# Post-norm decoder: layer norms by logarithm and exponential, and the first self-attention's strips three slots apart

### What is the reference?

```python
x = ln(x + L0_attn(x))          # 32 heads of 16, causal, with biases
x = ln(x + L0_xattn(x, ctx))    # 32 query heads, 8 key/value heads
x = ln(x + L0_ffn(x))           # relu^2 MLP + latent expert, times top-2 gate sum, own layer norm
x = ln(x + L1_attn(x))          # rotary, 8 key/value heads, causal
x = ln(x + L1_xattn(x, ctx, mask))
x = ln(x + L1_ffn(x))           # low-rank experts, softmax over the top 2 of 4

def ln(x, eps=1e-5):
    return (x - mean(x)) / sqrt(var(x) + eps)
```

### What was edited?

A norm's factor 1/sqrt(var + eps) was a square root on ScalarE and a reciprocal on VectorE; it becomes exp(-0.5 * ln(var + eps)), two activations on ScalarE with a semaphore between them, in all norms of the program: the six of the reference's outer `ln` and the inner one of the first feed-forward. In the first self-attention only, the steps of successive strips stand three slots apart instead of two (`self.pace`), and what follows them starts three slots later (`back_at` 23 instead of 20). With pace 2 the new expressions give the old slots (the transposes 11.6 + 2r, the value product 19.5, the copy of its result 20).

```diff
--- before.py
+++ after.py
@@ -299,14 +299,15 @@
 class Norm:
 
 
+
     def __init__(self, nc, a, eps, tiles):
         self.nc = nc
         self.stats = [a.sb(f"stats{u}", [128, 6]) for u in range(tiles)]
         self.mv = [a.sb(f"mv{u}", [128, 2]) for u in range(tiles)]
-        self.std = [a.sb(f"std{u}", [128, 1]) for u in range(tiles)]
+        self.lnv = [a.sb(f"lnv{u}", [128, 1]) for u in range(tiles)]
         self.rstd = [a.sb(f"rstd{u}", [128, 1]) for u in range(tiles)]
         self.eps = eps
-        self.var_ready, self.std_ready = a.sem("var_ready"), a.sem("std_ready")
+        self.var_ready, self.ln_ready, self.std_ready = a.sem("var_ready"), a.sem("ln_ready"), a.sem("std_ready")
 
     def statistics(self, chain, u, src):
         chain.link(self.nc.vector.bn_stats(self.stats[u][:, :], src))
@@ -315,19 +316,19 @@
 
     def root(self, act, u, count):
         act.wait_ge(self.var_ready, count)
-        self.nc.scalar.activation(self.std[u][:, :], self.mv[u][:, 1:2], ACT.Sqrt, bias=self.eps[:, 0:1]).then_inc(self.std_ready, 1)
+        self.nc.scalar.activation(self.lnv[u][:, :], self.mv[u][:, 1:2], ACT.Ln, bias=self.eps[:, 0:1]).then_inc(self.ln_ready, 1)
+        act.wait_ge(self.ln_ready, count)
+        self.nc.scalar.activation(self.rstd[u][:, :], self.lnv[u][:, :], ACT.Exp, scale=-0.5).then_inc(self.std_ready, 1)
 
     def deviation(self, dve, chain, u, dst, src, gamma, count):
 
         dve.wait_ge(self.std_ready, count)
-        chain.link(self.nc.vector.reciprocal(self.rstd[u][:, :], self.std[u][:, :]))
         chain.link(self.nc.vector.scalar_tensor_tensor(out=dst, in0=src, scalar=self.mv[u][:, 0:1], in1=gamma,
                                                        op0=ALU.subtract, op1=ALU.mult))
 
     def apply(self, dve, chain, u, dst, src, count):
 
         dve.wait_ge(self.std_ready, count)
-        chain.link(self.nc.vector.reciprocal(self.rstd[u][:, :], self.std[u][:, :]))
         return self.nc.vector.tensor_scalar(dst, src, self.mv[u][:, 0:1], self.rstd[u][:, 0:1],
                                             ALU.subtract, ALU.mult)
 
@@ -345,7 +346,8 @@
         self.x_src, self.xT_src = x_src if x_src is not None else (None, None)
         self.rounds = TILES
 
-        self.front_at, self.back_at = (0, 20) if layer == 0 else (1, 2)
+        self.front_at, self.back_at = (0, 23) if layer == 0 else (1, 2)
+        self.pace = 3 if layer == 0 else 2
         L0 = layer == 0
         NQ = D if L0 else 2 * D
         NKC = D if L0 else 2 * 128
@@ -540,7 +542,7 @@
             pe.wait_ge(s["s_add"], 4 * i + 1)
             scores(range(3, 4))
         for r in range(4):
-            yield at + 11.6 + 2 * r
+            yield at + 7.6 + (r + 2) * self.pace
             pe.wait_ge(s["n_sb"], 4 * i + r + 1)
             if not L0:
                 if r < 2:
@@ -550,7 +552,7 @@
             for t in range(4):
                 mm = pe.transpose(self.pT_bank[r][:, t * 128:(t + 1) * 128], self.sc[:, r, 2 * t:2 * t + 2, :], ident[:, :])
             mm.then_inc(s["pT_ps"], 1)
-        yield at + 19.5
+        yield at + 9 + 5.25 * self.pace
         pe.wait_ge(s["pT_sb"], 4 * i + 4)
         for t in range(4):
             for hh in range(2):
@@ -590,7 +592,7 @@
         nc.vector.memset(self.vz[:, :, :, :], 0.0).then_inc(self.setup, 1)
         nc.vector.memset(self.eps[:, :], 1e-5).then_inc(self.eps_ready, 1)
         self.chain_front = Chain(dve, self.s["chain_front"], (0 if self.layer == 0 else 4) + 4 * 2, self.pad)
-        self.chain_back = Chain(dve, self.s["chain_back"], 2, self.pad)
+        self.chain_back = Chain(dve, self.s["chain_back"], 1, self.pad)
 
     def prepare_mask(self, dve):
         nc = self.nc
@@ -667,7 +669,7 @@
             nc.vector.reciprocal(self.rs[:, r, :], self.sm[:, r, :]).then_inc(s["rs_sb"], 1)
 
         for r in range(5):
-            yield at + 8 + 2 * r
+            yield at + 8 + r * self.pace
             if r < 4:
                 mask_and_maximum(r)
             if r >= 1:
@@ -734,15 +736,15 @@
             nc.scalar.activation(self.xr[:, :], self.x[:, :], ACT.Copy).then_inc(s["xr_sb"], 1)
         for r in range(6):
             if r >= 2:
-                yield at + 8.2 + 2 * r
+                yield at + 8.2 + r * self.pace
                 act.wait_ge(s["pT_ps"], 4 * i + r - 1)
                 nc.scalar.activation(self.pT[:, r - 2, :, :].rearrange("p t c -> p (t c)"), self.pT_bank[r - 2][:, :],
                                      ACT.Copy).then_inc(s["pT_sb"], 1)
             if r < 4:
-                yield at + 9 + 2 * r
+                yield at + 9 + r * self.pace
                 act.wait_ge(s["s_sub"], 4 * i + r + 1)
                 nc.scalar.activation(self.sc[:, r, :, :], self.sc[:, r, :, :], ACT.Exp).then_inc(s["p_sb"], 1)
-        yield at + 20
+        yield at + 9.5 + 5.25 * self.pace
         act.wait_ge(s["att_ps"], i + 1)
         for b in range(2):
             last = nc.scalar.activation(self.attT[:, :, b * SP_:(b + 1) * SP_],
@@ -772,7 +774,7 @@
             ge(pool, s["y_sb"], i)
             nc.gpsimd.tensor_tensor(self.xr[:, :], self.x[:, :], self.bo[:, :], ALU.add).then_inc(s["xr_sb"], 1)
         for r in range(4):
-            yield at + 10.5 + 2 * r
+            yield at + 10.5 + r * self.pace
             pool.wait_ge(s["rs_sb"], 4 * i + r + 1)
             nc.gpsimd.tensor_tensor(self.sc[:, r, :, :], self.sc[:, r, :, :],
                                     self.rs[:, r, :].unsqueeze(2).to_broadcast([128, 8, SP_]), ALU.mult).then_inc(s["n_sb"], 1)
@@ -999,7 +1001,7 @@
                 last = nc.vector.memset(self.lg[u][:, :], NEG)
             last.then_inc(self.setup, 1)
         dve.wait_ge(self.setup, self.n_setup)
-        self.chain = Chain(dve, self.s["chain_dve"], self.T * (2 * self.NN + (3 if self.layer == 0 else 8)), self.pad)
+        self.chain = Chain(dve, self.s["chain_dve"], self.T * (self.NN + (3 if self.layer == 0 else 8)), self.pad)
 
     def vector(self, dve, i):
         nc, T, s, bank, chain, norm = self.nc, self.T, self.s, self.bank, self.chain, self.norm
```

### Where does the old version spend its time?

The page is one execution under the profiler, slowest core; times in us unless marked ns, Lnnn a source line. Parts: engine busy times, 40 slices in busy tenths (PEclk is TensorE's granted clock), DMA queues, the critical chain, the costliest instruction groups (busy, mean ns, idle before and its releaser), DMA issues. The chain is left out here.

```text
span 2574.2 us, 53837 instructions
## 1 busy us (share of the span) xinstructions
PE 2176.0 (85%) x22810; PEld 1309.8 (51%) x22810; DVE 1459.3 (57%) x2220; ACT 1176.8 (46%) x2332; POOL 141.0 (5%) x174
## 2 busy tenths in 40 slices
PE   6999999998992888888867888888539999999966
PEld 4666666666660333333335666666404555555433
DVE  4344254344343888888714444444347777777636
ACT  3343343343330788888831222222107777777721
POOL 1011011011000000000000000000000000000000
PEclk9999999999995999999988999998759999999986
DMA  7545445455425233333260000000162333333120
GB/s 271 180 140 180 159 162 176 140 176 177 125 103 112 56 89 74 84 74 84 52 212 9 18 19 18 18 18 10 24 115 49 73 72 73 73 71 66 38 85 29
DMA packets 149736, 238.29 MB, mean 93 GB/s; under 512 B 77480, under 2 KB 91544, under 8 KB 149496
## 3 DMA queue, kind: packets, MB, share of 16 engines
q1 hardware_dynamic: 149496, 234.86, 33.6%
HBM read 151.56 MB, written 79.07 MB: 90 GB/s over the span
## 5 line engine op out<-in xcount | busy, mean ns | idle before, releaser
L1567 DVE TENSOR_REDUCE xa_mxp<-xa_mps 128x2 f32<-128x1000 f32 (+1 forms) x704 | 785.8, 1147 | 223.7 <-PE xa_mps L1409 174.5
L1526 ACT ACTIVATE xa_p<-xa_sps 128x448 f32<-128x448 f32 (+1 forms) x1536 | 751.1, 541 | 323.5 <-PE xa_sps L1462 311.1
L1462 PE MATMUL xa_sps<-xa_qst,xa_kst 50*128 50x224 f16 (+2 forms) x3072 | 358.6, 264 | 68.3 <-ACT xa_p L1526 66.2
L1409 PE MATMUL xa_mps<-xa_kst,xa_qst 48*128 48x500 f16 (+3 forms) x1536 | 296.5, 399 | 99.0 <-DMA xa_kst<-xa_const 88.6
L1448 PE MATMUL xa_ops<-xa_p,xa_v 128*32 128x224 f32 x6144 | 369.7, 359 | 0.0
L1462 PEld LDWEIGHTS xa_sps<-xa_qst,xa_kst 50*128 50x128 f16 (+2 forms) x3072 | 167.6, 98 | 338.2 <-ACT xa_p L1526 301.4
L1448 PEld LDWEIGHTS xa_ops<-xa_p,xa_v 128*32 128x32 f32 x6144 | 164.4, 109 | 156.8 <-issue 54.4
L285 DVE SCALAR_TENSOR_TENSOR kv_klo<-kv_kps,kv_khi 128x500 f16<-128x500 f32 x96 | 65.2, 679 | 297.1 <-ACT kv_khi L240 297.1
L213 PE MATMUL kv_vps<-kv_whi,kv_clo 128*128 128x256 f16 (+1 forms) x768 | 217.5, 283 | 2.1 <-issue 2.1
L213 PE MATMUL kv_vps<-kv_whi,kv_chi 128*128 128x256 f16 (+1 forms) x768 | 218.0, 284 | 1.2
L213 PE MATMUL kv_vps<-kv_wlo,kv_chi 128*128 128x256 f16 (+1 forms) x768 | 217.9, 284 | 0.0
(11 more groups left out here) (170 smaller groups left out, 2453.0 us busy)
## 6 DMA issues: line engine op xcount, KB each, us to landing
kv_ctx<-in_ctxT SPq DMA_DIRECT2D x64, 750.0 KB, 9.4
scr_v<-kv_vout SPq DMA_DIRECT2D x32, 824.0 KB
xa_v<-scr_v SPq DMA_DIRECT2D x32, 824.0 KB
scr_k<-kv_khi SPq DMA_DIRECT2D x64, 375.0 KB
xa_kst<-scr_k SPq DMA_DIRECT2D x64, 281.2 KB, 4.0
xa_kst<-scr_k SPq DMA_DIRECT2D x32, 562.5 KB
scr_k<-kv_klo SPq DMA_DIRECT2D x32, 375.0 KB
scr_x<-sa_x SPq DMA_DIRECT2D x16, 256.0 KB
```

The costliest lines, as they stand in the source:

```text
L1409: mm = pe.matmul(mps[bank][row:row + n, 512 * r:512 * r + NP], qst[ut][b:b + CR, a0, cols], kst[ut][b:b + CR, a0, keys(part)], start=True, ...
L1462: mm = pe.matmul(sps[(n + r) % SR][0:rows_of(k), s * QG:(s + 1) * QG], kst[u][b:b + KR, a0, ch], qst[u][b:b + KR, a0, :], start=True, stop ...
L1526: nc.scalar.activation(p[0:rows, n % PR, :], sps[n % SR][0:rows, 0:QP], ACT.Exp).then_inc(p_sb, 1)
L1567: return nc.vector.tensor_reduce(dst, src, AX.X, ALU.max)
```

### How fast was the old version?

| what | us |
|---|---|
| median of 3 timed runs | 2576.2 |
| lowest and highest | 2571.37, 2581.38 |
| profiled execution: its time, its span | 2575.98, 2574.2 |
| TensorE busy in the span | 2176.0 (85%) |
| VectorE, ScalarE, GpSimd busy | 1459.3, 1176.8, 141.0 |
| mean granted TensorE clock, share of full speed | 0.924 |

### What did the forecast say?

TensorE was taken to bound the first stage, busy 691 of 760 us. Savings of 10 us from the strips and 6 from the norms, 16 in all, gave 2561 us, with a range of 2534 to 2581.

### Faster or slower?

New time over old: 1.0062, so slower.

| | before | after |
|---|---|---|
| median of 5 timed runs, us | 2581.0 | 2597.17 |
| profiled span, us | 2574.2 | 2591.5 |
| table loads on ScalarE | 40 | 113 |
| ScalarE busy, us | 1176.8 | 1280.3 |
| first maximum matmul of cross-attention 0 starts at | 813.4 | 794.6 |

The kernel became slower: the ratio of the times is 1.0062, with a 95% interval of 1.0047 to 1.0076. The stages moved in opposite directions. What stands before cross-attention 0 lost 19 us of the span, and what follows gained 36. The profiled execution of before, at 2575.98 us, is quicker than the medians of before's timed runs (2581.0 here and 2579.9 beside the experiments), so differences of spans against it come out up to 6 us away from those of timed medians.

The account below looks back on a forecast made before the run.

Parts of the forecast that it names:

- 10 from the strips: First stage: three-slot spacing cuts TensorE's waits for divided strips by 1.3 us a round, times 8 rounds is 10 us.
- 6 from the norms: Third and last stages: without the load before a root, about 3 us less in each.
- The step that failed: Norms: the 1.28 us table load before a root goes; a second activation of 0.29 us replaces a 0.16 us reciprocal.
- The rival: Norms: logarithm and exponential don't share a loaded table, adding some 60 us, ending near 2620 us; slower had chance 0.11.
- The order of VectorE: First stage: strip 1's mask, maximum and subtraction and strip 0's sum stand behind a 1.67 us context split awaiting ScalarE.
- 5.1 to 5.4 us: First stage: TensorE's estimated waits for divided strips in a round after the change, against 6.7 us before.
- 6.7 us for a round: First stage: TensorE's waits in the examined round before the change, from which the 1.3 us saving was reckoned.
- the clock, which the forecast named: First stage: granted clock 0.97, part of the rest being lower-level matmuls after waits; nearer 2520 us if strips wait-free and clock holds.
- 3 us less in the third stage: Third stage: one norm of a tile loses some 0.6 us of load delay, others lengthen 0.15; about 3 us over 8 tiles.

### Why was the prediction wrong?

The forecast was 2561 us, some 16 less than before (2576 by the three runs then known): 10 from the strips, whose steps now stand three slots apart, and 6 from the norms. The kernel took 2597 us against 2581.

**The cause of the slowdown is the table loads of ScalarE.** The new norm takes a logarithm and then an exponential. The compiled kernel loads a table of 1.28 us before each of the two in all 56 norms: 112 loads, where the old kernel had 20 before roots and 19 before softmax exponentials. With an Identity in place of the logarithm, all else kept, one load was left and the kernel took 2539.6 us in place of 2597.2. With the norms alone changed it took 2623.4, 44 more than the old kernel, and with the Identity there 2567.9. The wider spacing alone gave 2546.8, a saving that the loads more than ate up.

**The step that failed** is the one that said that "the table load of 1.28 us before a root goes". It took for granted that one loaded table serves both functions, which nothing in the trace of before could show, as it holds no logarithm. In its place the runs showed a load before the logarithm and another before the exponential of every norm, which cost 57.6 us against the kernel with a single load. The rival was named, with two loads of 1.28 us for each norm and an end near 2620 us. Its mechanism is what happened, and any way of being slower had been given a chance of 0.11. Its time was not right: 2620 is the forecast plus some 60 us for 24 norms of the third stage. That stage has 32 norms, and their 64 loads, 82 us of ScalarE's time, made it only 30 us longer. That the norms alone came to 2623 us is a coincidence. The Trainium skill, "ScalarE: Activation LUTs", section "Table sets: the hidden batching unit", says that a logarithm and then an exponential need one load, since one shipped set has both. The trace disagrees: 56 loads before the logarithms and 56 before the exponentials. In "ScalarE activation tables: per-element evaluation and per-set limits", section "Table sets in the compiler and the runtime", the Trainium skill says that the compiler back end places the loads block by block, greedily for the longest run. The trace has no run that joins the two functions. Why the compiler did not take the common set stays open; no run here bears on it.

**Where the loads hurt.** In the third stage, the first feed-forward woven with the second self-attention, they cost 30 us (567.3 against 537.0 with the Identity). TensorE's wait for a tile that VectorE has normed is the largest part of it: it rose from 25.1 to 43.6 us in 7 waits, and with the Identity in after it is 21.4. This is the line of before, then that of after:

```profile
PE sa_bank L480 <- DVE ff_x L331: 25.1, 7, 4.1
```

```profile
PE sa_bank L482 <- DVE ff_x L332: 43.6, 7, 6.7
```

In the last stage they cost 11 us (108.7 against 97.9 with the Identity). Four tiles go through together, and their norms queue on ScalarE. In the chain of waits of after one norm follows another every 3.1 us, two loads and two small activations:

```profile
2534.11 0.29 ACT ff_lnv L319
2534.42 1.28 ACT L321
2535.93 1.28 ACT L319
2537.23 0.29 ACT ff_lnv L319
```

The term that the prediction didn't have at all is the norms' part in the first stage. There no wait of TensorE for a normed tile is listed, but ScalarE also copies the value products out, and TensorE waits for these copies. Two loads and two activations in a row keep ScalarE busy for 3.1 us, and TensorE waits up to 1.6 us for a copy, once in each of 8 rounds. The timeline of after, ScalarE and then TensorE:

```profile
556.47 1.28 ACT L319 ACT_TABLE_LOAD   x1
557.76 0.29 ACT L319 ACTIVATE sa_lnv<-sa_mv,sa_eps 128x1 f32<-128x1 f32 x1
558.07 1.28 ACT L321 ACT_TABLE_LOAD   x1
559.37 0.20 ACT L321 ACTIVATE sa_rstd<-sa_lnv 128x1 f32<-128x1 f32 x1
559.48 0.64 ACT L249 ACTIVATE kv_vout<-kv_vps 128x256 f32<-128x256 f32 x2
...
559.90 0.28 PE L213 MATMUL kv_vps<-kv_whi,kv_chi 128*128 128x256 f16 x1 [1.56 <-ACT kv_vout L249]
```

It is where the loads stand that costs, for the old kernel has one load fewer in this stage. There a root's load and activation held ScalarE for 1.6 us, the other load of a round came some 46 us earlier, before the first strip's exponential, and no wait for a copy is listed:

```profile
521.73 1.28 ACT L744 ACT_TABLE_LOAD   x1
...
567.43 1.28 ACT L318 ACT_TABLE_LOAD   x1
568.72 0.30 ACT L318 ACTIVATE sa_std<-sa_mv,sa_eps 128x1 f32<-128x1 f32 x1
568.92 0.74 ACT L249 ACTIVATE kv_vout<-kv_vps 128x256 f32<-128x256 f32 x2
```

With the logarithm the first stage is 8.7 us longer than with the root at the new spacing, and 11.7 at the old. Against the Identity it is 12.4 and 10.6 us longer, near the 12.2 and 12.6 us of waits for copies.

**The strips: right in kind, too small by a factor of three.** The forecast was 10 us for the wider spacing; alone it gave 33 by the timed medians (2546.8 against 2579.9) and 27 by the spans of the two traces. The order of VectorE was read rightly: the first strip's sum now stands behind a context split and its transpose still waits. The waits that the forecast priced were only a part. Over the stage TensorE's wait for a divided strip fell from 41.5 to 27.5 us, which is 14 where 10 were put. In a round it was expected to keep 5.1 to 5.4 us and keeps 2.7 or 4.2: the two waits are of 2.7 and 1.5 us where 3.4 and 1.7 were put, and the second comes in half of the rounds. The base of the sum was off as well. Its 6.7 us for a round added up the wait of the matmuls and that of the weight loads before the same strip (3.2 us for the matmuls); TensorE's own two waits came to 5.0 to 5.8 us.

Two terms were not in the sum. One is the wait for a context split, which fell from 24.3 to 19.3 us. This is the line of before:

```profile
PE kv_kps L203 <- DVE kv_clo L261: 24.3, 8, 17.6
```

The other is the clock, which the forecast named and did not price. The same 6417 matmuls took 678.3 us before and 668.0 with the spacing alone. Up to 744 us of the span the clock of before stands at 0.5, the lower level of 1.2 GHz, for 41.0 us in all, in six of the eight rounds. With the spacing alone it does for 13.7 us, in four rounds. 27 us less at half the clock would save 14, an estimate from these two figures, against the 10.3 measured. In before, the wait of 3.2 us up to 538.49 is followed, 1.1 us later, by such a stretch:

```profile
539.60:543.00 3.40, 3.40 (x19) 2.98 (x18) 1.41 (x1) 0.56 (x2) 0.00 (x0) 0.51 0.33 71
```

The length of the waits alone doesn't tell when the clock falls. In another round of before, TensorE waited 2.6 and 3.2 us and the clock stayed at 1.00 for the whole round (first line). With the spacing alone it fell in the rounds with the single wait of 2.7 us (second line), and not in those with the waits of 2.7 and 1.5 us:

```profile
110.00:202.00 92.00, 85.09 (x816) 60.08 (x815) 39.40 (x55) 34.92 (x61) 9.83 (x7) 1.00 0.50 164
```

```profile
110.00:202.00 92.00, 88.60 (x827) 62.27 (x826) 39.68 (x56) 36.05 (x63) 8.50 (x7) 0.98 0.53 170
```

So there were fewer falls of the clock with the new spacing; what spared them stays open.

**The norms without loads.** The forecast had 3 us less in the third stage and as much in the last. With the Identity, and so with no table loads, the third stage stays at 537.0 to 537.3 us (537.6 before), and the last falls by 4 to 6. The second activation of a norm took 0.20 us where 0.29 were put. In the third stage the loads of the old kernel did cost TensorE waits: without them it is idle for 104.5 us in place of 109.3, at the same spacing. But the same 4318 matmuls take 432.5 us in place of 427.8, at a granted clock of 0.87 in place of 0.88, so nothing is left of it. What lowered the clock stays open.

### What carries over to other kernels?

Before replacing a function on ScalarE by two others, compile and count the table loads: whether logarithm and exponential share a loaded table couldn't be told from the kernel before, which has no logarithm, and here it turned a saving of 33 us into a loss of 16. The number of loads alone doesn't give the price. In the first stage one load more cost 9 to 12 us, as two loads stood together ahead of a copy that TensorE waits for, and in the third 47 more cost 30, as part of them ran while ScalarE waited anyway. A change made of two parts is worth timing in parts, since here one alone gave a ratio of 0.9866 and the other 1.0164.

### What did the runs show of the hardware?

A load before an activation whose input wasn't ready added nothing to its chain: it ran from 1600.04 to 1601.32, and the activation waited for VectorE until 1602.10. A load took 1.28 us in every run, and nothing more is seen around it: load, activation, load, activation of 1.28, 0.29, 1.28 and 0.20 us repeat every 3.1 us. GpSimd's pass over a strip took 2.41 us next to VectorE's split to fp16 and 1.04 us away from it. Over the first 750 us GpSimd was busy for 68.17 us with the spacing alone and for 78.86 before, 10.7 less. The granted clock did not follow the length of TensorE's waits: it stayed at 1.00 after waits of 2.6 and 3.2 us in one round, and stood at the lower level for some 3.4 us after a single wait of 2.7 in another kernel.
